# A combined key in the sums by source, their row loads split over two queues, and the logits' source parts spread by DMA

## The edit

The mask is folded into the source number: an edge with source s gets the key s if row < col, s + 8192 if row > col, and s + 16384 if neither (the padding and the loops). One comparison of 128 columns, 64 for either direction, then gives the one-hots that were a comparison of 64 and a multiplication with the masks. The difference to the window's base moves from VectorE to ScalarE. The row load of a group is cut into partitions 0 to 63 on SyncE's queue and 64 to 127 on ScalarE's. The one-hots are built two groups ahead instead of one and have four buffers instead of two. In the logits, the source's low bits are broadcast to all partitions by a DMA instead of a matmul; the target's stay with the matmul.

```diff
 AWIN = 64
+KEY = 8192
 INV2, INV3, INV6 = 1 / math.sqrt(2), 1 / math.sqrt(3), 1 / math.sqrt(6)
...
             link(nc.vector.memset(a.meta[:], 0.0))
-            link(nc.vector.tensor_copy(a.meta[:, :, 0], f[:, :, 0]))
             link(tt(a.meta[:, :, 1], f[:, :, 0], f[:, :, 1], ALU.is_lt))
             link(tt(a.meta[:, :, 2], f[:, :, 0], f[:, :, 1], ALU.is_gt))
+            stt = nc.vector.scalar_tensor_tensor
+            link(stt(out=a.meta[:, :, 0], in0=a.meta[:, :, 1], scalar=-2.0 * KEY, in1=f[:, :, 0], op0=ALU.mult,
+                     op1=ALU.add))
+            link(stt(out=a.meta[:, :, 0], in0=a.meta[:, :, 2], scalar=-1.0 * KEY, in1=a.meta[:, :, 0], op0=ALU.mult,
+                     op1=ALU.add))
+            link(ts(a.meta[:, :, 0], a.meta[:, :, 0], 2.0 * KEY, None, ALU.add))
...
     nc = core.nc
-    S = {n: core.sem(f"g3_{n}") for n in ("spread", "hot_src", "distance", "hot_dst", "picked", "hot_high", "prod", "logit")}
+    S = {n: core.sem(f"g3_{n}") for n in ("loads", "spread", "hot_src", "distance", "hot_dst", "picked", "hot_high", "prod", "logit")}
     row_in = [core.sem(f"g3_row_in{h}") for h in range(4)]
+    wide_in = [core.sem(f"g3_wide_in{h}") for h in range(4)]
     s_ones, s_split = core.sem("g3_ones"), core.sem("g3_split")
...
         sb = lambda n, s, d=F32: core.sb(f"g3_{n}", s, d, ctx)
-        row = sb("row", [1, 4, 2, GE], BF16)
+        row = sb("row", [1, 4, GE], BF16)
+        wide = sb("wide", [P, 4, GE], BF16)
         ones = sb("ones", [1, P], BF16)
...
         block = ctx.enter_context(nc.Block())
-        spread = [[core.bank[2 * h + s] for s in range(2)] for h in range(2)]
+        spread = [core.bank[h] for h in range(2)]
         pick = [core.bank[4 + h] for h in range(2)]
...
                 sp.wait_ge(S["spread"], k.back4)
-                for s in range(2):
-                    sp.dma_start(row[:, k.h4, s, :], a.low_rows[s:s + 1, k.span(GE)]).then_inc(row_in[k.h4], 16)
+                sp.wait_ge(S["hot_src"], k.back4)
+                sp.sem_inc(S["loads"], 1)
+                sp.dma_start(row[:, k.h4, :], a.low_rows[1:2, k.span(GE)]).then_inc(row_in[k.h4], 16)
+                sp.dma_start(wide[:, k.h4, :], a.low_rows[0:1, k.span(GE)].broadcast_to([P, GE])).then_inc(
+                    wide_in[k.h4], 16)
...
             def spread_rows(k):
-                pe.wait_ge(row_in[k.h4], k.landed(2))
-                pe.wait_ge(S["hot_src"], k.back2)
+                pe.wait_ge(row_in[k.h4], k.landed(1))
                 pe.wait_ge(S["distance"], k.back2)
-                for s in range(2):
-                    last = nc.tensor.matmul(spread[k.h2][s][:, :], ones[:], row[:, k.h4, s, :], start=True,
-                                            stop=True)
-                last.then_inc(S["spread"], 1)
+                nc.tensor.matmul(spread[k.h2][:, :], ones[:], row[:, k.h4, :], start=True, stop=True).then_inc(
+                    S["spread"], 1)
...
                 act.wait_ge(S["hot_dst"], k.prev)
-                nc.scalar.activation(distance[:], spread[k.h2][1][:, :], ACT.Abs, bias=minus_row[:, 0:1]).then_inc(
+                nc.scalar.activation(distance[:], spread[k.h2][:, :], ACT.Abs, bias=minus_row[:, 0:1]).then_inc(
                     S["distance"], 1)
...
             def low_hots(k):
-                dve.wait_ge(S["spread"], k.done)
+                dve.wait_ge(wide_in[k.h4], k.landed(1))
                 dve.wait_ge(S["picked"], k.back2)
-                nc.vector.tensor_scalar(hot[:, k.h2, 0, :], spread[k.h2][0][:, :], a.iotaP[:, 0:1], None,
+                nc.vector.tensor_scalar(hot[:, k.h2, 0, :], wide[:, k.h4, :], a.iotaP[:, 0:1], None,
                                         ALU.is_equal).then_inc(S["hot_src"], 1)
...
     H = 128
-    S = {n: core.sem(f"a3_{n}") for n in ("rel", "eq", "hot", "sums", "added", "mixed", "mixed_copied", "turned",
+    S = {n: core.sem(f"a3_{n}") for n in ("rel", "hot", "sums", "added", "mixed", "mixed_copied", "turned",
                                           "own")}
...
             row = core.sb("a3_row", [P, 4, TG, ROW], F32, ectx)
-            rel = core.sb("a3_rel", [P, 2, TG], F32, ectx)
-            eq = core.sb("a3_eq", [P, 2, TG, AWIN], F32, ectx)
-            hot = core.sb("a3_hot", [P, 2, TG, 2, AWIN], F32, ectx)
-            iota = core.sb("a3_iota", [P, AWIN], F32, ectx)
+            rel = core.sb("a3_rel", [P, 4, TG], F32, ectx)
+            hot = core.sb("a3_hot", [P, 4, TG, 2 * AWIN], F32, ectx)
+            iota = core.sb("a3_iota", [P, 2 * AWIN], F32, ectx)
             win = core.sb("a3_win", [1, NG], I32, ectx)
...
+            rows = a.rows[0:EP].rearrange("(g p j) c -> g p (j c)", p=P, j=TG)
             @block.sync
             def _(sp):
-                rows = a.rows.rearrange("(g p j) c -> g p (j c)", p=P, j=TG)
                 def step(at):
...
                     sp.wait_ge(S["sums"], k.back4)
-                    sp.dma_start(row[:, k.h4, :, :].rearrange("p j c -> p (j c)"),
-                                 rows[k.span(1)].rearrange("a p f -> (a p) f")).then_inc(in_[k.h4], 16)
+                    sp.dma_start(row[0:64, k.h4, :, :].rearrange("p j c -> p (j c)"),
+                                 rows[k.span(1), 0:64].rearrange("a p f -> (a p) f")).then_inc(in_[k.h4], 16)
...
                     pe.wait_ge(S["hot"], k.done)
-                    pe.wait_ge(in_[k.h4], k.landed(1))
+                    pe.wait_ge(in_[k.h4], k.landed(2))
                     pe.wait_ge(S["added"], k.back2)
...
                         last = nc.tensor.matmul(o[k.h2][:, 0:2 * AWIN], row[:, k.h4, j, 0:H],
-                                                hot[:, k.h2, j, :, :].rearrange("p s w -> p (s w)"),
+                                                hot[:, k.h4, j, :],
                                                 start=j == 0, stop=j == TG - 1)
...
+            @block.scalar
+            def _(act):
+                act.sem_inc(S["rel"], CREDIT)
+                def load(k):
+                    act.wait_ge(S["sums"], k.back4)
+                    act.dma_start(row[64:P, k.h4, :, :].rearrange("p j c -> p (j c)"),
+                                  rows[k.span(1), 64:P].rearrange("a p f -> (a p) f")).then_inc(in_[k.h4], 16)
+                def relative(k):
+                    act.wait_ge(in_[k.h4], k.landed(2))
+                    act.wait_ge(S["hot"], k.back4)
+                    nc.scalar.activation(rel[:, k.h4, :], row[:, k.h4, :, H], ACT.Identity,
+                                         bias=a.baseB[:, k.span(1)], scale=-1.0).then_inc(S["rel"], 1)
+                def step(at):
+                    if at(0):
+                        relative(at(0))
+                    if at(3):
+                        load(at(3))
+                passes(act, step, ahead=3)
             @block.vector
...
                 nc.vector.memset(acc[:, 0, :], 0.0).then_inc(s_init, 1)
-                nc.vector.tensor_copy(iota[:], a.iota[:, 0:AWIN]).then_inc(s_win, 1)
+                nc.vector.tensor_scalar(iota[:, 0:AWIN], a.iota[:, 0:AWIN], -1.0, None, ALU.mult).then_inc(s_win, 1)
+                nc.vector.tensor_scalar(iota[:, AWIN:2 * AWIN], a.iota[:, 0:AWIN], -1.0, -1.0 * KEY, ALU.mult,
+                                        ALU.add).then_inc(s_win, 1)
                 nc.vector.tensor_copy(win[:], a.win0[:]).then_inc(s_win, 1)
-                dve.wait_ge(s_win, 2)
+                dve.wait_ge(s_win, 3)
                 dve.wait_ge(s_init, 2)
-                for n in ("rel", "eq", "hot", "added"):
+                for n in ("hot", "added"):
                     dve.sem_inc(S[n], CREDIT)
-                def relative(k):
-                    dve.wait_ge(in_[k.h4], k.landed(1))
-                    dve.wait_ge(S["eq"], k.back2)
-                    nc.vector.tensor_scalar(rel[:, k.h2, :], row[:, k.h4, :, H], a.baseB[:, k.span(1)], None,
-                                            ALU.subtract).then_inc(S["rel"], 1)
-                def compare(k):
+                def one_hots(k):
                     dve.wait_ge(S["rel"], k.done)
-                    dve.wait_ge(S["hot"], k.back2)
-                    nc.vector.tensor_tensor(eq[:, k.h2], iota[:].unsqueeze(1).broadcast_to([P, TG, AWIN]),
-                                            rel[:, k.h2, :].unsqueeze(2).broadcast_to([P, TG, AWIN]),
-                                            ALU.is_equal).then_inc(S["eq"], 1)
-                def one_hots(k):
-                    dve.wait_ge(S["eq"], k.done)
-                    dve.wait_ge(S["sums"], k.back2)
-                    nc.vector.tensor_tensor(
-                        hot[:, k.h2], eq[:, k.h2].unsqueeze(2).broadcast_to([P, TG, 2, AWIN]),
-                        row[:, k.h4, :, H + 1:H + 3].unsqueeze(3).broadcast_to([P, TG, 2, AWIN]),
-                        ALU.mult).then_inc(S["hot"], 1)
+                    dve.wait_ge(S["sums"], k.back4)
```

(16 more changed lines are left out.)

## What the kernel has to compute

```python
row, col = (edge_index[0], edge_index[1])
concat = jnp.concatenate([xn[col], xn[row]], axis=-1)
logits = jax.nn.leaky_relu(concat @ w_att + b_att, SLOPE)
flow_in = jnp.concatenate([xn[col], edge_attr], axis=-1)

def direction(mask, w1, b1, g1, be1, w2, b2, g2, be2):
    attn = _masked_softmax(logits, mask[:, None])
    h = attn * flow_in
    h = _block(h, w1, b1, g1, be1)
    h = _block(h, w2, b2, g2, be2)
    h = jnp.where(mask[:, None], h, 0.0)
    return jax.ops.segment_sum(h, row, num_segments=n)
flow_d2t = direction(row < col, ...)
flow_t2d = direction(row > col, ...)
```

## The kernel as it stood

| what | before |
|---|---|
| median of 3 runs | 7120.69 us (7116.83 to 7127.87) |
| the profiled execution | 7104.4 us, span 7102.7 us |
| TensorE busy | 5454.9 us (77%) |
| VectorE busy | 5123.9 us (72%) |
| ScalarE busy | 2137.1 us (30%) |
| GpSimd busy | 4039.4 us (57%) |
| logits, first to last matmul with one-hots | 4068.6 to 4420.8 us |
| sums by source, first to last matmul | 6633.6 to 7028.4 us |
| sums, 6900 to 7000 us | TensorE 64.49, VectorE 75.88, ScalarE 0.00 us busy, granted clock 0.93 |
| logits, 4300 to 4400 us | TensorE 98.88, VectorE 90.06, ScalarE 75.78 us busy, granted clock 0.50 |

### Profiler output for the unedited kernel

One profiled execution on the slowest core, in us unless ns is written; L12 is line 12 of the kernel. 1 busy time (PEld: TensorE's weight loads), 2 busy tenths in 40 slices (PEclk: granted clock), 3 DMA queues, 4 the chain that ended last, 5 costly groups with the idle time before them and its releaser, 6 DMA issues. The chain is left out here.

```text
span 7102.7 us, 147656 instructions
## 1 busy us (share of the span) xinstructions
PE 5454.9 (77%) x38609; PEld 4092.5 (58%) x38609; DVE 5123.9 (72%) x18612; ACT 2137.1 (30%) x5581; POOL 4039.4 (57%) x4120
## 2 busy tenths in 40 slices
PE   3999998455555577777776398699999999999664
PEld 2777777244444445666664144476666666666553
DVE  4888888455555525777775698588888888888676
ACT  1000000200000001000000176377777777777100
POOL 1777776077777704777773000477777777777100
PEclk7999999666656666999998655799999999999898
DMA  1333333022222201222221100344444444444343
GB/s 52 88 87 89 86 89 78 13 63 64 63 63 63 62 1 45 66 66 66 66 66 31 54 1 1 91 131 131 130 129 131 129 130 130 129 131 126 108 139 91
DMA packets 355214, 582.57 MB, mean 82 GB/s; under 512 B 100443, under 2 KB 197144, under 8 KB 355042
## 3 DMA queue, kind: packets, MB, share of 16 engines
q0 software_dynamic: 183040, 362.91, 18.0%
q1 hardware_dynamic: 172130, 219.18, 10.8%
HBM read 510.18 MB, written 71.52 MB: 82 GB/s over the span
## 5 line engine op out<-in xcount | busy, mean ns | idle before, releaser
L556 POOL DMA_INDIRECT e_rows<-table_dram,e_idx x1632 | 1592.4, 976 | 546.1 <-issue 512.3
L1997 PE MATMUL bank<-x_w,x_hid 128*128 128x128 f32 x6528 | 953.4, 289 | 5.8 <-ACT x_hid L2046 5.8
L769 POOL DMA_INDIRECT e_rows<-table_dram,e_idx x816 | 814.8, 999 | 248.4 <-issue 246.9
L1946 POOL DMA_INDIRECT message_rows_dram<-x_row,x_pidx x816 | 803.1, 984 | 266.3 <-issue 245.9
L1938 POOL DMA_INDIRECT x_y<-flow_table_dram,x_idx x816 | 784.3, 961 | 270.1 <-issue 198.9
L1997 PEld LDWEIGHTS bank<-x_w,x_hid 128*128 128x128 f32 x6528 | 797.0, 192 | 104.6 <-ACT x_hid L2046 6.2
L812 PE MATMUL bank<-e_rows,e_hot 128*128 128x160 f32 x1632 | 440.0, 440 | 504.5 <-DMA e_rows<-table_dram,e_idx 254.7
L626 PE MATMUL bank<-e_hot,e_prod_v 128*96 128x96 f32 x4896 | 782.5, 269 | 0.0
L621 PE MATMUL bank<-e_hot,e_prod_s 128*128 128x128 f32 x3264 | 712.5, 301 | 72.3 <-DVE l_acc_x L689 47.2
L576 ACT ACTIVATE e_hid<-bank 128x256 f32<-128x256 f32 x408 | 156.8, 384 | 1930.4 <-PE bank L599 1920.6
L668 DVE TENSOR_TENSOR e_prod_s<-bank,e_rows 128x128 f32<-128x128 f32 x1632 | 461.5, 283 | 354.9 <-DMA e_rows<-table_dram,e_idx 354.2
(11 more groups left out here) (381 smaller groups left out, 10118.7 us busy)
## 6 DMA issues: line engine op xcount, KB each, us to landing
a_row<-message_rows_dram SPq DMA_DIRECT2D x204, 264.0 KB, 2.7
x_ea<-in_attr64T SPq DMA_DIRECT2D x408, 128.0 KB
x_scaled<-attn_rows_dram SPq DMA_DIRECT2D x408, 128.0 KB
e_rows<-table_dram,e_idx POOLq DMA_INDIRECT x2448, 2.5
e_attr<-in_attr64T SPq DMA_DIRECT2D x408, 64.0 KB
x_y<-flow_table_dram,x_idx POOLq DMA_INDIRECT x816
message_rows_dram<-x_row,x_pidx POOLq DMA_INDIRECT x816
e_attr<-in_attr8T SPq DMA_DIRECT2D x408, 8.0 KB
```

Of the source, the lines that this page charges most:

```text
L556: nc.gpsimd.indirect_dma_start(rows[:, k.h4, j, :], None, t.table, bass.IndirectOffsetOnAxis(ap=idx[:, k.h4, j:j + 1], axis=0)).then_inc(r ...
L769: nc.gpsimd.indirect_dma_start(rows[:, k.h4, j, :], None, t.table, bass.IndirectOffsetOnAxis(ap=idx[:, k.h4, j:j + 1], axis=0)).then_inc(r ...
L1946: nc.gpsimd.indirect_dma_start(a.rows, bass.IndirectOffsetOnAxis(ap=pidx[:, k.h2, j:j + 1], axis=0), row[:, k.h2, j, :], None).then_inc(se ...
L1997: nc.tensor.matmul(o[:, s * O:(s + 1) * O], hid[:, s, c, e], w2[:, s, c, :], start=(j % 2 == 0 and s == 0 and c == 0), stop=False, skip_gr ...
```

## Expected

The prediction took a loop through ScalarE's program order to bound the sums by source. 7121 + 257 (sums) - 45 (logits) + 2 (key operations) gave about 7335 us, range 7220 to 7430.

## Measured

Run time went up by 6.2%.

The changed kernel takes 7561.84 us (median of 4 runs, 7550.71 to 7583.64) against 7124.28 us for the kernel before beside it: a ratio of 1.0618, with a 95% interval of 1.0592 to 1.0645. It is slower by about 438 us.

The account below looks back on a forecast made before the run.

Parts of the forecast that it names:

- the mechanism that the prediction named: Sums by source: ScalarE's program order closes a loop that separates successive groups' matmuls, +1.26 us a group, about +257 us.
- the length of one turn: Sums by source: issue, index, one-hots to add, add to matmul, matmuls and hops take 3.0 us, 3.2 with clock mix.
- The granted clock: Sums by source: TensorE busy under half the time, eight matmuls can take 2.04 us; a mix gives 3.2 us a turn.
- ScalarE and the hops: Sums by source, per turn: DMA issue 0.33 us, relative index 0.22, three semaphore hops and register work some 0.35.
- the second spread product: Logits: one of two spread matmuls goes, ScalarE alone sets the pace; 0.22 us a group, 45 us in all, off.
- The two additional operations for the key: Building the combined key: two more operations cost about 2 us.
- The way to the other side: Sums by source: ScalarE far enough ahead, some 1.3 us a group, whole near 6945 us; chance of faster 0.08.
- The 0.9 us for VectorE's work: Sums by source: VectorE keeps only the one-hots and the add, about 0.9 us a group.

## Looking back

### Why the prediction was wrong in size

**Main cause, predicted and shown.** The changed kernel took 7561.84 us against 7124.28. The sums by source went from 1.94 to 4.30 us a group, their stage from 401 to 885 us in the profiled executions, because ScalarE's order closes a loop: the relative index of group k+2 stands behind the load of k+4, which waits for the sums of k; the one-hots of k+2 stand ahead of the add of k-1 on VectorE; and the matmuls of k+1 wait for that add. With only the index moved one group ahead on ScalarE, and both half loads kept, a group took 2.09 us and the kernel 7089.01 us (0.9976 of the time before). With the whole load back on SyncE's queue and only the index left on ScalarE, a group took 1.89 us and the kernel 7037.2 us in a single run. So the direction came by the mechanism that the prediction named.

The wait sits on the engine that issues the DMA, not in the DMA queue: in the trace the index on ScalarE is put down to the matmuls (`<-PE bank`, after 4.02 us of idle time), though its rows had been issued nearly 10 us earlier and such loads land after 3.1 us. In its section "Anatomy of one DMA — SWDGE (gpsimd) path", the page "DMA: Bandwidth & Descriptors" of the Trainium skill says that the DMA engines do not wait on semaphores and that the issuing sequencer does, ahead of dispatch. The rows here, of a DMA that ScalarE issues, agree.

**The step that failed: the length of one turn.** It was put at 3.0 us at the full clock, and at 3.2 us with some of the low clock mixed in, giving +257 us. It measured 4.30 us. The missing 1.1 us x 204 is 224 us, nearly the whole distance from 7335 to 7562. It has two parts: 0.67 us of the clock, 0.87 instead of 0.2, and about 0.4 us on ScalarE and in the hops between the engines.

- The granted clock. The prediction added only 0.2 us for it. In the changed kernel it is 0.50 throughout the stage, which is the lower of the two levels, 1.2 GHz; eight matmuls take 2.05 instead of 1.16 us and end the turn each time. With other matmuls put into TensorE's idle time, the loop kept, the clock was 1.00, a group took 3.43 us and the kernel 7353.77 us in a single run. So the clock costs 4.30 - 3.43 = 0.87 us a group, about 178 us, and the loop at the full clock 3.43 - 1.94 = 1.49 us, about 304 us. The page "TensorE: Matmul & The Clock Gate" of the Trainium skill says in "Part 1: The HAM clock gate" that the slow clock is the default and activity releases it. The two runs, 0.50 without and 1.00 with the added work, agree.
- ScalarE and the hops. The issue of a DMA of half the size was priced like the whole one on SyncE, 0.33 us; it takes 0.50. The index was priced like VectorE's, 0.22; it takes 0.30. All hops and register work together were put at 0.35 us; from the end of the matmuls to the issue are 0.18 us, from the issue to the index 0.22 us in most turns and 0.54 in about every fourth, and from the index to the one-hots 0.03, on average 0.51 us. That is 0.17 + 0.08 + 0.16 = 0.41 us too little, and with the added matmuls, at the full clock, the turn was 3.43 us and not 3.0.

**The logits: mechanism right, size a little off.** ScalarE was to lose its wait for the second spread product and to set the pace, 45 us in all. The stage got 58.5 us shorter, 355.5 to 297, with ScalarE busy for 268.7 of the 297. Before, ScalarE waited for the spread products 199 times, 119.4 us with one wait of 59.0 us at the stage's start, so 60.4 us within the stage; after, only the one at the start is left. With the logits part alone the kernel took 7051.33 us, 0.9922 of the time before. The two additional operations for the key were put at about 2 us; in the trace after, the three that make it take 1.63, 1.62 and 0.92 us in place of one copy of 0.90, so 3.3 us more.

**The way to the other side did not come.** The prediction's strongest rival was that ScalarE gets far enough ahead not to feel its wait for the sums, and that a group then takes 1.3 us, called VectorE's own time. Even with the load off ScalarE, and so no wait for the sums ahead of the index in ScalarE's own order, a group took 1.89 us: ScalarE then waited 168 of 200 us for rows to land. The 0.9 us for VectorE's work was right (184 us / 204 = 0.90). The rival had no term for the turn through the loads: a row buffer comes free only with the sums of four groups back, and a load lands 2.7 us after its issue.

### What to carry to other kernels

Before a DMA issue is put on a computing engine's queue, look at what its semaphore wait stands in front of in that engine's program order, and follow the chain around to see how many groups one turn spans: here one moved line made it two instead of one and gave back 452 us of the stage. Where a new loop makes TensorE wait in every turn, price the turn at both levels of its clock and let the range reach both: here the lower one cost 0.87 us a turn. And when an engine's work is cut, count the turn through the loads as well, since the saved time may only become a wait for data.

### What was not expected of the hardware

The half load of 132 KB costs more to issue than the whole one of 264 KB: 0.469 us on SyncE and 0.500 us on ScalarE, against 0.333 us, in every run that split it. The two halves landed in 2.6 and 3.1 us (medians in the changed kernel), the whole in 2.7, so cutting the load by partitions brought the rows no earlier. "DMA: Bandwidth & Descriptors" of the Trainium skill says under "Issuing engines are not separate DMA queues" that issuing from several engines saves only the issue time. Here not even that was saved: 0.333 us on SyncE became 0.469 there and 0.500 on ScalarE. Why the issue is dearer was not tried.

More work can be faster: in the single run with four more float32 products a group, into a bank that nobody reads, each turn was 0.87 us shorter and the granted clock 1.00 instead of 0.50.
